# GpSimd's gate-times-weight products wait layer by layer for the second to fifth set of maxima

## What was changed

gated(l) waits for set l + 2 of the maxima in every layer. Before, only layer 0 waited, for the first set, and the other layers followed at once. The number and order of GpSimd's instructions stay the same: gated(0), gated(1), bias of chain 0, gated(2), bias of chain 1, gated(3).

```diff
             def gated(l):
 
                 pool.wait_ge(gates_ready, l // 2 + 1)
-                if l == 0:
-
-                    pool.wait_ge(nmax_ready, 1)
+
+                pool.wait_ge(nmax_ready, l + 2)
                 pool.wait_ge(ld_w[l], 16 * W_LOADS[l])
                 pool.wait_ge(ld_row, 16)
                 last = pool.tensor_tensor(wout[l][:, :], wout[l][:, :], gates[:, l, 0, :], ALU.mult)
```

## The computation

```python
for l in range(4):
    sh1, sc1, g1, sh2, sc2, g2 = split(f(c) @ wada[l] + bada[l], 6)       # from the condition
    h = norm(x) * (1 + sc1) + sh1
    o = attention(h) if l < 3 else gelu(h @ ssm_w1 + b)                    # softmax(q k^T / sqrt(8)) v
    x = x + g1 * (o @ wout[l] + bout[l])
    h = norm(x) * (1 + sc2) + sh2
    x = x + g2 * (act(h @ wup[l]) @ wdown[l] + bdown[l])
```

## Where the time went without the edit

| what | value |
|---|---|
| time, median of 3 runs | 243.09 us (242.7 to 243.26) |
| profiled execution, its own time | 242.99 us |
| its span, slowest core | 241.2 us (cores: 238.9 to 241.2) |
| granted TensorE clock, mean of the slowest core | 0.950 |
| busy: PE, DVE, ACT, POOL | 201.1, 153.0, 140.4, 45.9 us |
| L918 starts, first five sets | 37.42, 41.82, 55.13, 61.97, 68.05 us |
| GpSimd starts the products of layers 0, 1, 2, 3 | 37.92, 39.98, 43.55, 46.70 us |
| GpSimd adds the biases of chains 0 and 1 | 42.87, 46.02 us, 0.72 us each |
| first fold's reciprocal and product on VectorE (L1035, L1036) | 62.25, 62.54 us |
| first output projection's update of x on VectorE | 81.47 us |

### Profiler output for the unedited kernel

One profiled execution on the slowest core, in us unless ns is written; L12 is line 12 of the kernel. 1 busy time (PEld: TensorE's weight loads), 2 busy tenths in 40 slices (PEclk: granted clock), 3 DMA queues, 4 the chain that ended last, 5 costly groups with the idle time before them and its releaser, 6 DMA issues.

```text
span 241.2 us, 6280 instructions; the slowest of 8 cores (238.9 to 241.2 us)
## 1 busy us (share of the span) xinstructions
PE 201.1 (83%) x2467; PEld 137.3 (57%) x2467; DVE 153.0 (63%) x392; ACT 140.4 (58%) x292; POOL 45.9 (19%) x96
## 2 busy tenths in 40 slices
PE   0769999189999899799699879999987879997764
PEld 0569545056675566477477657666646755443642
DVE  4787679988978878444757796686334548800231
ACT  5583756147878665765235466769866551287231
POOL 3572007900000101100105022141331100000111
PEclk9995799959999999999959999999999999999999
DMA  4999200000000000000000000000000000000000
GB/s 88 113 375 299 69 0 3 3 1 3 3 3 3 0 3 3 3 3 0 3 1 3 1 3 3 3 3 3 3 0 3 0 0 3 1 5 0 0 4 11
DMA packets 6463, 6.21 MB, mean 26 GB/s; under 512 B 1741, under 2 KB 5410, under 8 KB 6434
## 3 DMA queue, kind: packets, MB, share of 16 engines
q1 hardware_dynamic: 6434, 5.81, 9.1%
HBM read 5.67 MB, written 0.07 MB: 24 GB/s over the span
## 4 chain that ended last, share of the span: by engine, by line
PE 60%; DVE 17%; ACT 8%; issue 5%; DMA 4%; POOL 2%; SPq 2%; DVEq 0%; ACTq 0%; POOLq 0%
PE o_acc L1148 11%; PE spare L1268 9%; PE smax L1099 8%; PE st L1128 7%; DVE nmax L907 6%; DMA wada<-in_wada 4%; PE spare L1315 4%; DVE nmax_parts L918 3%; PE spare L1279 3%; PE st L1188 3%; PE spare L1081 2%; PE smax L1166 2%; ACT probs L693 2%; PE spare L1195 2%; PE spare L1215 2%
## 5 line engine op out<-in xcount | busy, mean ns | idle before, releaser
L907 DVE TENSOR_REDUCE nmax<-smax 128x1 f32<-128x512 f32 (+3 forms) x144 | 77.9, 595 | 17.2 <-PE smax L1099 8.7
L693 ACT ACTIVATE probs<-st 128x512 f32<-128x512 f32 x120 | 65.1, 595 | 15.6 <-PE st L1128 10.3
L1099 PE MATMUL smax<-kx,qx 64*128 64x512 bf16 (+3 forms) x144 | 39.7, 363 | 3.9 <-DVE nmax L907 2.3
L1148 PE MATMUL o_acc<-probs,vx 128*9 128x128 f32 x960 | 39.3, 280 | 0.7 <-POOL probs L669 0.5
L1128 PE MATMUL st<-qx,kx 64*128 64x128 bf16 x416 | 32.8, 225 | 0.7 <-ACT probs L693 0.3
L640 POOL TENSOR_TENSOR rstd<-ve,minus_half 128x1 f32<-128x1 f32 (+1 forms) x17 | 10.4, 609 | 119.7 <-DVE ve L875 77.6
L1148 PEld LDWEIGHTS o_acc<-probs,vx 128*9 128x9 f32 x960 | 19.9, 91 | 11.1 <-issue 2.7
L1128 PEld LDWEIGHTS st<-qx,kx 64*128 64x128 bf16 x416 | 21.4, 97 | 5.6 <-ACT probs L693 2.0
L1099 PEld LDWEIGHTS smax<-kx,qx 64*128 64x128 bf16 x144 | 11.7, 94 | 19.6 <-DVE nmax L907 7.5
L1188 PE MATMUL st<-lay_k,ident 128*128 128x256 bf16 x133 | 19.8, 273 | 0.0
L886 DVE TENSOR_TENSOR x<-spare,x 128x128 f32<-128x128 f32 (+1 forms) x16 | 5.2, 324 | 20.6 <-PE spare L1315 14.2
(11 more groups left out here) (138 smaller groups left out, 293.3 us busy)
## 6 DMA issues: line engine op xcount, KB each, us to landing
wada<-in_wada SPq DMA_DIRECT2D x3, 384.0 KB, 10.3
row<-in_row_vecs SPq DMA_DIRECT2D x1, 896.0 KB, 9.8
wqkv<-in_wqkv SPq DMA_DIRECT2D x3, 192.0 KB, 9.5
wup<-in_wup SPq DMA_DIRECT2D x2, 256.0 KB, 6.6
wdown<-in_wdown SPq DMA_DIRECT2D x2, 256.0 KB, 8.4
wup<-in_wup SPq DMA_DIRECT2D x1, 341.0 KB
qx<-max_rows SPq DMA_DIRECT2D x18, 4.0 KB
x<-in_x SPq DMA_DIRECT2D x2, 128.0 KB, 3.1
```

The source lines that it names most:

```text
L693: nc.scalar.activation(probs[:, v % PROB_SLOTS, :], st[v % ST_BANKS][:, :], ACT.Exp, scale=SCALE).then_inc(exp_done, 1)
L907: nc.vector.tensor_reduce(nmax[:, n % NMAX_SLOTS, c:c + 1], smax[i % MAX_BANKS][:, 0:max_keys(j)], AX.X, ALU.max, negate=True).then_inc(sm ...
L1099: last = mm(smax[i % MAX_BANKS][:, 0:n], qx[l % 2][rows_, h % PLACES, q_slice(j)], kx[l % 2][rows_, k_place(l, h), 0:n], start=True, stop= ...
L1148: last = mm(o_acc[VW * r:VW * r + HD + 1, 128 * g:128 * g + 128], vx[l % 2][:, H * kt + R * g + r, :], probs[:, v % PROB_SLOTS, 128 * r:12 ...
```

## On the chip

The kernel now needs 2.9% less time.

The kernel with the change takes 236.68 us (median of 4 runs, 234.79 to 237.81), the kernel before 243.18 us beside it. The measured ratio is 0.9714, 95% interval 0.9677 to 0.9751. Applied to the time before, it gives 6.95 us less (6.1 to 7.9); the two medians alone differ by 6.50 us. The profiled execution took 236.96 us, with spans of 232.7 to 235.2 us on the eight cores against 238.9 to 241.2 us before.

What follows compares the result with a forecast made beforehand. The prediction took VectorE's queue to set the pace around the change: 243.1 us less 6.8 us for the held operation and 1.0 us for the clock gives 235.3 us, between 233.6 and 237.3 us.

Steps and rivals of the forecast that it cites:

- The main cause: Second set's max_parts operation, L918 at 41.82 us: 7.01 us on the chain becomes 0.17 us, so 6.8 us come off.
- Held while GpSimd works: VectorE, 41.82 to 48.82 us: an operation with both operands in SBUF gets through only when GpSimd's string ends.
- The pieces cost nothing new: GpSimd's pieces, about 2.1 to 3.7 us, end before each next L918; results needed only near 80 us; no added work.
- The rival in which the pieces hold VectorE for all their 11.1 us: First fold at 62.3 us and maxima after each set: 11.1 us held instead of 6.8, 247.4 us; chance of slower 0.03.
- The clock: TensorE, 6 us after the pause, clock 0.53: three score rounds from 1.94 to about 1.5 us, 1.2 us, 1.0 counted.
- The sum of 7.8 us: Whole kernel: 6.8 us for the hold and 1.0 us for the clock, taken off 243.1 us to give 235.3 us.

## Afterwards

### Why the prediction was right

It said that the change gains by freeing VectorE, named the instruction, and forecast 235.3 us (233.6 to 237.3); measured were 236.68 us. Its steps:

**The main cause.** Before the change, GpSimd multiplied gates into weights from 37.92 to 48.81 us without a gap (the string). VectorE's small operation that splits the second set of row maxima of the attention scores into two bf16 numbers reads two operands from SBUF; it began at 41.82 us and ended at 48.82 us, together with that string, in 7.00 us instead of 0.17 us. TensorE could not go on and had 0.84 us of work in 7 us. With the products broken up by waits, the operation takes 0.17 us: 6.8 us off the path that sets the end. Three runs show that this is the cause. With the whole string moved behind the second set but left in one piece, the operation of the third set took 6.04 us and the kernel 243.34 us, no gain (the hold was 1.0 us shorter, but what its cores were ahead by they mostly lost again in later stretches at a lower clock). With the string broken up and started at the old moment, it took 236.45 us, all of the gain. With the old unbroken string, and the splitting operations replaced by ones with a single operand in SBUF (the low part of the maxima left out), each took 0.16 us beside GpSimd and the ratio was 0.9668, again all of the gain and about 1.0 us more, which came from later sets. That run also changed the kind of operation, but in the kernel before a tensor_tensor with one operand in SBUF and one in PSUM took 0.69 us beside GpSimd's products and without them alike.

**Held while GpSimd works.** The prediction read this from two ends that fall together (48.82 and 48.81 us) and from reductions out of PSUM that went on at full pace meanwhile. It also read that the same operation of the other sets takes 0.16 or 0.17 us; that holds for all but the thirteenth set, where it took 0.59 or 0.60 us on every core. The Trainium skill, "SBUF — State Buffer", section "Who interferes with whom", states it: a VectorE instruction with two SBUF inputs contends with a GpSimd instruction that reads SBUF, since its second input comes through the shared read interface, and one with at most one SBUF input outside the 2-port modes doesn't. The run with single operands agrees, 0.16 us against 7.00 us. The same page, section "Summary: rules for kernel authors", says that with two SBUF inputs the second one to issue blocks until the first finishes. The thirteenth set agrees: its two operations ended at 142.76 and 143.35 us, and beside them ran two GpSimd instructions from 141.96 to 143.33 us, about 0.7 us each. The second set does not: one of GpSimd's products takes 0.45 us and VectorE waited through 15 changes of instruction, so there the measured hold is a string's, not an instruction's. Pauses of about 0.1 us in it were enough for nearly all of the gain (237.19 us with four of them; 236.85 us, a single execution, with one ahead of the request).

**The pieces cost nothing new.** The prediction said that each piece of the broken string would be over before VectorE's next splitting operation, with sets 6 to 7 us apart. The first part held: each of the four pieces of 2.1 to 3.6 us ended before the next one, and those of the first five sets took at most 0.17 us. The sets came 5.4 to 7.7 us apart, which was still enough, and the first output projection came later than all of them. The rival in which the pieces hold VectorE for all their 11.1 us (247.4 us) did not come. Its first-named victims, the reciprocal and the product with which VectorE normalises the first attention output, took 0.25 and 0.29 us, but both were over or nearly so when the third piece began (54.52 us on core 7, against ends at 54.22 and 54.54 us), and each reads at most one operand from SBUF, so they hardly tested it.

**The clock.** The prediction gave 1.0 us for the stretch behind the pause, where the granted clock was 0.53. On the same core the distance from the second to the third set fell by 7.93 us, from 13.31 to 5.38 us. The held operation explains 6.83 us of it, and 1.1 us are left. They are two waits of VectorE for TensorE's scores, 0.45 and 0.65 us, which came behind the hold and are gone after the change. VectorE, core 7, kernel before:

```profile
51.87 1.29 DVE L907 TENSOR_REDUCE nmax<-smax 128x1 f32<-128x512 f32 x2 [0.45 <-PE smax L1099]
53.81 1.29 DVE L907 TENSOR_REDUCE nmax<-smax 128x1 f32<-128x512 f32 x2 [0.65 <-PE smax L1099]
```

The way to the 1.0 us was rougher than its size: the prediction took three rounds of scores from 1.94 to about 1.5 us each, which would be 1.3 us and not the 1.2 us it gives. A round took 1.10 to 1.48 us after the change (1.30 us on average), and VectorE's reductions, 1.29 us for two of them, then set the pace. That the clock alone made the rounds slow wasn't tried apart from the hold.

**What was a little off.** The sum of 7.8 us (6.8 us for the hold and 1.0 us for the clock) was one core's sum, and the time is that of the slowest core. Core 7's span did fall by 8.5 us, but the measured gain is 6.95 us (6.1 to 7.9). In the profiled execution after the change the slowest core is another one: it came to its first splitting operation at 38.78 us, 1.57 us after core 7. Over the eight cores the distance from the second to the third set fell by 7.8 us on average and the span by 6.6 us. The 1.2 us between them are three parts: the second set came 0.5 us later; the tenth to eleventh set took 10.00 to 10.51 us (mean 10.2) instead of 9.03 to 10.82 us (mean 9.8), with a granted clock in 110 to 130 us of 0.74 to 0.83 instead of 0.74 to 0.91; and from the last set to the end it took 30.6 to 32.6 us (mean 31.0) instead of 30.6 or 30.7 us. The 32.6 us are core 2's, whose clock was 0.66 in 212 to 222 us. The longer end shows in the profiled executions of all the other changed kernels too (means of 30.9 to 31.3 us); whether it and the other two come from the shifted work or from chance wasn't tried.

### What to carry to other kernels

When GpSimd has a long string of elementwise work over SBUF, look for short VectorE operations with two operands in SBUF beside it: here one of 128x8 elements lasted as long as the rest of the string. Break the string at places that the other engine's progress sets, shorter than the distance between such operations, or give the operation a form with at most one operand in SBUF; moving the string as a whole only moves the wait. Such a wait shows as a tiny instruction with an absurd length, counted as busy time of VectorE, and not as idle time.

### What the runs showed of the hardware that was not expected

A string of back-to-back GpSimd products of 0.45 us held VectorE's two-operand operation across 15 changes of instruction (7.00 us; 6.04 us when the whole string came one set later), on every core to within 0.04 us. With one pause of about 0.1 us 1.7 us before the request, the operation got in at the next change of instruction (0.41 us), in the middle of an otherwise unbroken string; with one 1.1 us after the request it was held just to that pause (1.13 us). But 5.0 us after a pause one request got in within 0.21 us, where others at 3.9, 4.9 and 7.4 us were held. Neither the time since the pause nor the number of GpSimd's instructions since it explains all of these (10, 12 and 17 had started where it was held, 11 where it got in). Nor does the moment within GpSimd's instruction: the held requests came about 0.2 to 0.3 us after its last start, those let in about 0.1 to 0.3 us after it. The cause is open.

Other parts of the kernel before show the milder case, a hold to GpSimd's next change of instruction. Beside GpSimd's rotation of queries and keys, up to 19.8 us, VectorE's products of 128x128 fp32 with both operands in SBUF took 0.48 to 0.63 us, and 0.29 us once GpSimd was done. They don't look slowed throughout: the three at 17.14, 17.68 and 18.71 us each ended 0.19 us after GpSimd's next start (17.45, 17.97 and 19.15 us), and the second had asked 2.3 us after a pause of GpSimd's (15.33 to 15.41 us). VectorE and GpSimd, core 7, kernel before:

```profile
17.14 0.50 DVE L1006 TENSOR_TENSOR newton<-qk_rs 128x128 f32<-128x128 f32 x1
17.68 0.48 DVE L1007 TENSOR_TENSOR newton<-newton,ss 128x128 f32<-128x128 f32 x1
...
18.71 0.63 DVE L1006 TENSOR_TENSOR newton<-qk_rs 128x128 f32<-128x128 f32 x1
...
20.30 0.29 DVE L1006 TENSOR_TENSOR newton<-qk_rs 128x128 f32<-128x128 f32 x1
...
17.45 0.56 POOL L655 TENSOR_TENSOR turned<-rows,sines 128x192 f32<-128x192 f32 x1
17.97 0.56 POOL L656 TENSOR_TENSOR turned<-rows,cosines 128x192 f32<-128x192 f32 x1
...
19.15 0.64 POOL L659 TENSOR_TENSOR rows<-turned 128x192 f32<-128x192 f32 x1
```

The thirteenth set of maxima shows it again, beside two instructions of GpSimd that mask the probabilities. These holds stand in the kernel after the change as well (0.59 and 0.55 us):

```profile
141.96 1.37 POOL L669 TENSOR_SCALAR_AFFINE_SELECT probs<-probs 128x512 f32<-128x512 f32 x2 [9.25 <-ACT probs L693]
142.17 0.59 DVE L918 TENSOR_TENSOR nmax_parts<-nmax 128x8 bf16<-128x8 f32 x1
142.80 0.55 DVE L919 TENSOR_TENSOR nmax_parts<-nmax,nmax_parts 128x8 bf16<-128x8 f32 x1
```
